# Two buffers for the row numbers of a token dispatch in a transformer block with routed experts

**Trace summary.** How to read it: one execution, slowest core, us unless ns; L and a number is a source line. 1 busy time by engine, 2 the same in 40 slices (tenths; PEclk the granted TensorE clock), 3 DMA queues, 4 the chain that set the end, 5 groups by cost and what they waited for, 6 DMA issues and landing times.

```text
span 1145.2 us, 23758 instructions
## 1 busy us (share of the span) xinstructions
PE 1061.7 (93%) x6256; PEld 778.2 (68%) x6257; DVE 574.0 (50%) x1750; ACT 375.8 (33%) x1015; POOL 542.8 (47%) x449
## 2 busy tenths in 40 slices
PE   3999999999999647979999999999999999999998
PEld 3776776777777314547777777777777777777755
DVE  3447676676566524324444444444444444444445
ACT  1444535535444200113333333333333333333310
POOL 2000536437347175204655656566565656665620
PEclk9999999999999777999999999999999999999999
DMA  5213547447347277325666666666666666666678
GB/s 182 89 56 107 167 120 220 132 130 222 123 132 234 74 223 215 120 69 88 102 101 102 103 100 107 102 101 101 101 102 102 101 104 101 104 102 101 93 194 287
DMA packets 140182, 146.41 MB, mean 128 GB/s; under 512 B 13462, under 2 KB 131958, under 8 KB 140150
## 3 DMA queue, kind: packets, MB, share of 16 engines
q0 software_dynamic: 41472, 54.65, 28.8%
q1 hardware_dynamic: 92096, 84.49, 26.3%
q10 hardware_dynamic: 6582, 6.85, 2.3%
HBM read 69.93 MB, written 76.01 MB: 127 GB/s over the span
## 4 chain that ended last, share of the span: by engine, by line
PE 54%; issue 1%; ACT 0%; DVE 0%
PE pb L1631 23%; PE pb L1641 18%; PE pb L1619 4%; PE pb L1651 4%; PE pb L1670 3%; PE pb L1685 2%; ACT xeT L1498 0%; DVE wgu L1591 0%; ACT sg L1511 0%
## 5 line engine op out<-in xcount | busy, mean ns | idle before, releaser
L1484 POOL DMA_INDIRECT acc_d<-ye,token x224 | 349.2, 1559 | 282.2 <-DMA acc_d<-ye,token 119.1
L1631 PE MATMUL pb<-wgu,xeT 128*128 x896 | 304.8, 461 | 2.2 <-ACT xeT L1498 2.2
L253 POOL DMA_INDIRECT rows_d<-xp,slots x192 | 186.3, 970 | 246.8 <-issue 167.4
L1641 PE MATMUL pb<-wd,hT 88*128 x896 | 234.5, 384 | 9.4 <-issue 9.4
L1631 PEld LDWEIGHTS pb<-wgu,xeT 128*128 128x128 f32 x896 | 170.6, 191 | 63.4 <-issue 3.6
L1511 ACT ACTIVATE sg<-pb 128x177 f32<-128x177 f32 x224 | 71.5, 319 | 383.8 <-PE pb L1631 383.8
L1641 PEld LDWEIGHTS pb<-wd,hT 88*128 88x128 f32 x896 | 152.1, 190 | 30.1 <-issue 16.6
L1548 DVE COPY token<-xp 128x1 uint32<-128x1 uint32 x224 | 34.4, 154 | 263.3 <-ACT sg L1511 255.3
L897 PE MATMUL pg<-xnT,wqk 128*128 128x256 f32 x512 | 118.1, 382 | 0.3 <-ACT xnT L536 0.3
L1537 DVE COPY ye<-pb 128x256 f32<-128x256 f32 x224 | 95.0, 424 | 42.8 <-PE pb L1641 25.1
L897 PEld LDWEIGHTS pg<-xnT,wqk 128*128 128x128 f32 x512 | 94.9, 190 | 17.4 <-issue 5.2
(11 more groups left out here) (201 smaller groups left out, 1054.2 us busy)
## 6 DMA issues: line engine op xcount, KB each, us to landing
xp<-rows_d SPq DMA_DIRECT2D x224, 128.5 KB, 2.4
wgu<-acc_d SPq DMA_DIRECT2D x16, 512.0 KB, 8.1
wgu<-in_L_ffn_gate_w SPq DMA_DIRECT2D x16, 352.0 KB
wgu<-in_L_ffn_up_w SPq DMA_DIRECT2D x16, 352.0 KB
wd<-in_L_ffn_down_w ACTq DMA_DIRECT2D x2, 2816.0 KB
rows_d<-pad_row SPq DMA_DIRECT2D x8, 514.0 KB, 11.5
xt<-in_L_attn_x SPq DMA_DIRECT2D x16, 256.0 KB, 3.1
xr<-in_L_attn_x SPq DMA_DIRECT2D x16, 256.0 KB, 3.9
```

The lines of the kernel that those rows point to most:

```text
L253: pool.indirect_dma_start(R["rows_d"][:, :], bass.IndirectOffsetOnAxis(ap=R["slots"][:, b * ST + t, k:k + 1], axis=0), R["xp"][p][b][:, t, ...
L1484: pool.indirect_dma_start(acc_d[s % 2][:, :], bass.IndirectOffsetOnAxis(ap=token[s][:], axis=0), ye[z][:], None, compute_op=ALU.add).then_ ...
L1631: ins = nc.tensor.matmul(pb[:, 2 + p, 0:WIDE], xeT[p][:, k, :], wgu[:, bass.ds(e, 1), k, :].rearrange("p o c -> p (o c)"), start=(k == 0), ...
L1641: ins = nc.tensor.matmul(pb[:, 6 + p, 0:D], hT[p][:, k, :], wd[0:MH, bass.ds(e, 1), k, :].rearrange("p o d -> p (o d)"), start=(k == 0), s ...
```

**Timings so far.**

- median of three runs: 1147.65 us (1146.11 to 1149.48)
- profiled execution: 1147.26 us, of which the span of the trace is 1145.2 us
- TensorE matmuls busy: 1061.7 us, 93% of the span
- VectorE busy: 574.0 us, 50%
- GpSimd busy: 542.8 us, 47%
- ScalarE busy: 375.8 us, 33%
- dispatch transfers on GpSimd (L253): 192, 186.3 us busy, 970 ns each

**Task.**

```python
x = x + attention(layernorm(x))              # causal linear attention, 16 heads
xf = layernorm(x)
scores = sigmoid(xf @ w_router)              # [4096, 32]
sfc = scores + corr_bias
# the best 4 of 8 groups, by the sum of each group's two best
masked = where(group_mask, sfc, -inf)
_, topk_idx = top_k(masked, 6)
topk_w = take_along_axis(scores, topk_idx, axis=1)
combine = zeros((T, E)).at[arange(T)[:, None], topk_idx].add(topk_w)
eo = (silu(xf @ gate_w[e]) * (xf @ up_w[e])) @ down_w[e]     # for each expert e
routed = sum over e of combine[:, e] * eo[e]
shared = silu(xf @ sh_gate_w) * (xf @ sh_up_w) @ sh_down_w
out = x + routed + shared
```

**Change tried.** The buffer of the row numbers gets a second half, and each span writes and reads the half of its parity. Before it writes the row numbers of span j, VectorE waits until span j - 2 has landed, where it waited for span j - 1. The count `dispatched` starts at 2 instead of 1, and the waits that protect the token tiles `xp` are counted anew, with the same meaning. The dispatch is split in two: `rows_out` issues the transfers, and `dispatch` also waits for them to land. In phase_b GpSimd calls `rows_out` for the last two spans, so it doesn't wait between them.

```diff
--- before.py
+++ after.py
@@ -45,6 +45,7 @@
 NBLK = T // SP_TOK
 LATE = 3
 FREE = 1
+SETS = 2
 HEADROWS = 32
 
 ROUTE_LINKS = 19
@@ -121,7 +122,7 @@
         slot = sb("slot", [P, NB, E])
         slotm = sb("slotm", [P, NB, E])
         stop8 = sb("stop8", [P, NB, 8])
-        slots = sb("slots", [P, NB, 8], U32)
+        slots = sb("slots", [P, 2, NB, 8], U32)
 
         tri = sb("tri", [P, P], BF16)
         onesb = sb("onesb", [P, P], BF16)
@@ -160,7 +161,7 @@
     eng.sem_inc(passed, 1)
 
 
-def routing(nc, dve, R, pr, j):
+def routing(nc, dve, R, pr, j, p):
 
     k0 = 0
 
@@ -218,8 +219,8 @@
             ins = nc.vector.max(R["stop8"][:, n, :], R["slotm"][:, n, :])
         step(ins)
         for b in range(B):
-            dve.wait_ge(R["dispatched"][b], FREE + j)
-        nc.vector.tensor_scalar(R["slots"][:], R["stop8"][:], -1.0, None, ALU.add).then_inc(R["slots_made"], 1)
+            dve.wait_ge(R["dispatched"][b], SETS + j - 1)
+        nc.vector.tensor_scalar(R["slots"][:, p], R["stop8"][:], -1.0, None, ALU.add).then_inc(R["slots_made"], 1)
         nc.vector.tensor_tensor(R["next_row"][:], pr[:, NB * E:(NB + 1) * E], R["next_row"][:], ALU.add)\
           .then_inc(R["rank_read"], 1)
         dve.wait_ge(R["slots_made"], j + 1)
@@ -243,7 +244,7 @@
     ins.then_inc(R["rank_ready"], 1)
 
 
-def dispatch(pool, R, j, p):
+def rows_out(pool, R, j, p):
 
     apart(pool, R["slots_made"], j + 1, R["passed"])
     for b in range(B):
@@ -252,8 +253,13 @@
             for k in range(TOPK):
                 pool.indirect_dma_start(
                     R["rows_d"][:, :],
-                    bass.IndirectOffsetOnAxis(ap=R["slots"][:, b * ST + t, k:k + 1], axis=0),
+                    bass.IndirectOffsetOnAxis(ap=R["slots"][:, p, b * ST + t, k:k + 1], axis=0),
                     R["xp"][p][b][:, t, :], None).then_inc(R["scattered"][b], 16)
+
+
+def dispatch(pool, R, j, p):
+
+    rows_out(pool, R, j, p)
     for b in range(B):
         apart(pool, R["scattered"][b], 16 * ST * TOPK * (j + 1), R["dispatched"][b])
 
@@ -455,9 +461,11 @@
 
         @block.gpsimd
         def _(pool):
-            for free in (*xt_turned, *x2_made, *x2nT_stored, *x2_stored, *dispatched, *x2nT_made, score_made,
+            for free in (*xt_turned, *x2_made, *x2nT_stored, *x2_stored, *x2nT_made, score_made,
                          rank_read, *oT_made):
                 pool.sem_inc(free, FREE)
+            for free in dispatched:
+                pool.sem_inc(free, SETS)
             n = 0
 
             def link(ins):
@@ -601,8 +609,7 @@
             def residual_normal(i, p, first):
                 act.wait_ge(x2_shift, i + 1)
                 for b in range(B):
-                    if not first:
-                        act.wait_ge(dispatched[b], FREE + i - 1)
+                    act.wait_ge(dispatched[b], SETS + i - 1)
                     for t in range(ST):
                         nc.scalar.activation(xp[p][b][:, t, 0:D], x2[b][:, t, :], ACT.Identity,
                                              bias=shift2[:, b, t:t + 1], scale=rstd2[:, b, t:t + 1])\
@@ -774,8 +781,7 @@
 
             def row_ids(i, p, first):
                 for b in range(B):
-                    if not first:
-                        dve.wait_ge(dispatched[b], FREE + i - 1)
+                    dve.wait_ge(dispatched[b], SETS + i - 1)
                     nc.vector.tensor_copy(xp[p][b][:, :, D:ROW].bitcast(I32),
                                           ids[:, bass.ds((L // P) * b + ST * i, ST)].unsqueeze(2))\
                       .then_inc(id_made[b], 1)
@@ -783,7 +789,7 @@
             def one_span(i, p, first, last):
 
                 add_bias, group_scores, pick_groups, pick_experts, find_rows = (
-                    [lambda: None] * 5 if first else routing(nc, dve, R, pr, i - 1))
+                    [lambda: None] * 5 if first else routing(nc, dve, R, pr, i - 1, 1 - p))
                 if not last:
                     input_stats(i + 1)
                 mask_scores(i, 0)
@@ -1208,8 +1214,8 @@
             link(pool.iota(jj_i[:], pattern=[[P, 2]], base=0, channel_multiplier=1))
             link(pool.memset(onesE[:], 1.0))
             link(pool.memset(cnt[:], 0.0))
-            dispatch(pool, R, NSPAN - 2, 0)
-            dispatch(pool, R, NSPAN - 1, 1)
+            rows_out(pool, R, NSPAN - 2, 0)
+            rows_out(pool, R, NSPAN - 1, 1)
             for b in range(B):
                 pool.wait_ge(R["scattered"][b], 16 * ST * TOPK * NSPAN)
 
@@ -1282,7 +1288,7 @@
 
 
             add_bias, group_scores, pick_groups, pick_experts, find_rows = routing(
-                nc, dve, R, pb[:, 6, :], NSPAN - 1)
+                nc, dve, R, pb[:, 6, :], NSPAN - 1, 1)
             add_bias()
             group_scores()
             pick_groups()
```

**Effect.**

| | before | after |
|---|---|---|
| median (four runs each) | 1148.47 us (1146.11 to 1149.48) | 1135.54 us (1131.72 to 1137.28) |
| span of the profiled execution | 1145.2 us | 1129.7 us |
| first stage, attention | 397.8 us | 398.5 us |
| second stage, shared expert | 111.9 us | 95.5 us |
| third stage, routed experts | 635.5 us | 635.7 us |

What follows compares the result with a forecast made beforehand. The prediction took TensorE to set the pace in the shared-expert stage, its shortened wait then ending with ScalarE's third sigmoid. Sum: 1147.65 - 15.2 = 1132.4 us, 8 times in 10 between 1128.5 and 1137.0.

Steps and rivals of the forecast that it cites:

- The cause: Shared-expert stage: VectorE waits 23.75 us for the previous dispatch before the last span's row numbers; 412.4 instead of 436.12.
- the seven earlier spans: VectorE's row numbers before the last span: counted as six spans, following their inputs at once, nothing expected there.
- two dispatches in flight: Strongest way to the other side: last 24 issues 2.75 us instead of 1.27, landing at 502, about 1152 us; slower given 0.02.
- only part of TensorE's 23.45 us wait returns: Shared-expert stage: ScalarE's third sigmoid at 420.69 ends the wait; down product at about 422.8 instead of 437.95, 15.2 us earlier.
- The clock: Down product's restart after a gap of some 8 us: clock probably still low (8.09 us against 5.36 later), nothing counted.
- The landing: Last dispatch lands at about 466, close to SyncE reaching the routed rows at 465; hardly a new limit.
- the 6 us of the prediction: Time for the last dispatch to land after GpSimd's last issue ends at about 460: some 6 us.
- the routed stage only starts earlier: Routed experts, all TensorE: the stage only starts earlier; no term for it in the sum.
- the 15.2 of the sum: The only term of the sum: down product 15.2 us earlier, taken off 1147.65 us.

**Why the prediction was right, and where it was off.**

**The cause.** VectorE no longer stands before the row numbers of the last span until the dispatch before it has landed. It did so for 23.75 us (it wrote them at 436.12 us of the execution), with the hidden tile that TensorE needed behind it in its order; with two buffers it writes them at 413.40, and the shared-expert stage is 16.4 us shorter. In the seven earlier spans (the prediction counted six) there was no such wait to remove: VectorE stood for 1.6 us in all ahead of their row numbers. With the two buffers alone, GpSimd still waiting for the landing, the kernel took 1133.7 us, against 1136.07 us for the whole change and 1149.94 us for the kernel before on the same chip. With GpSimd's wait taken out alone and one buffer it took 1145.79 us against 1146.95: nothing. That two dispatches in flight would slow the last 24 issues to 2.75 us each did not happen: they still started 1.27 to 1.28 us apart.

**That only part of TensorE's 23.45 us wait returns.** The prediction put the new end of TensorE's wait at ScalarE's third sigmoid, held by the issue of the down weights, and the down product at 422.8 us. It started at 422.62, after a wait of 7.32 us. That the two agree to 0.2 us is in part luck: the stage began 0.7 us later than in the profile before, and the weights' issue took 12.35 us instead of 13.40; in a second profile of the changed kernel it took 13.67 us, and the product started at 424.50. With the second half of the weights issued by SyncE instead, that product started at 414.57 without a wait; the same edit on the kernel before left it at 438.26. So the two waits ran side by side, and the change uncovered the second. With that half issued about 20 us later on ScalarE, behind the third sigmoid of the second block, the issue took 0.30 us and the wait was gone: the kernel took 1122.82 us against 1146.95 for the kernel before. The Trainium skill, "DMA: Bandwidth & Descriptors", section "Issuing engines are not separate DMA queues", says that another issuing engine saves only the sequencer's time for starting a transfer, "usually small relative to the DMA itself". Here it was not small: the second issue held ScalarE for 12 to 14 us in each profile that had both halves of the weights issued by it one after the other.

**The clock.** It was expected to be low again at the restart, and was: the granted clock was 0.70 while the down product ran behind 7.32 us without matmuls (between the levels of 1.2 and 2.4 GHz), and its matmuls took 7.69 us, against 8.09 before and 5.46 where no wait preceded them. The 0.4 us that this gave back were counted as nothing.

**The landing.** The landing of the last dispatch was put at about 466 us, close to becoming a limit. SyncE found it done at 464.61, 1.5 us after its store, the distance of before (478.81 to 480.35). So the landing took at most 3.2 us after the last issue ended at 461.4; the 6 us of the prediction, which the dispatch before had taken (430.0 to 436.1 us), were too many. Even with the landing later (rows read at 470.60 with GpSimd's wait put back) the stage ended in time: 95.8 us.

**The step that was off.** That the routed stage only starts earlier was mis-sized: the sum counted nothing for a change of its length. The median came out at 1135.54 us, 3.1 us above the 1132.4 forecast, though inside the range; the first profiled execution, at 1131.72 us, lay close to the forecast, and it is the fastest of its four. The shared-expert stage gave 16.4 us, more than the 15.2 of the sum; the median of the whole kernel fell by only 12.9 us, and by 13.9 in a later series of runs of both kernels.

The routed stage took 635.7 us in the first profile and 639.3 us in a second one of the same kernel. There the first 10 us of the stage, behind a wait of 2.32 us in TensorE's matmuls in both, ran at a granted clock of 0.54 instead of 0.83 and the next 10 at 0.94 instead of 1.00, and the stage's first product with the down weights came 2.4 us later. The rest of the 3.6 us fits short waits ahead of the later products with the down weights (10.6 us in all instead of 9.0), for which the profile names no cause. With the second half of the weights issued by SyncE the routed stage took 638.8 us although its entry was the short one: there these waits came to 12.0 us.

In the five profiles of kernels with two buffers the routed stage took 635.7 to 639.5 us, in the three with one 633.3 to 635.5 us, and the long entry stood in three of the five and in none of the three. This is few, and the kernel before spreads by itself (1144.38 to 1151.14 us in 13 runs): whether the change lengthens the routed stage, and how, stays open.

**What to carry to other kernels.**

When a wait is to be taken away, look for the next one that ends inside it: the gain goes only up to there (the wait of 23.45 us shrank by 16.1 here), and the brackets of the engine after next tell it. A wait that stands in an in-order engine ahead of unrelated work costs what stands behind it; a second buffer of 32 numbers a partition removed it, while the landing wait on the engine that issued the transfers cost nothing here. Before a long transfer is issued on an engine that also computes, see whether one from the same queue is still on its way: 20 us later the same issue took 0.30 us.

**What the runs showed of the hardware.**

- The issue of a 2.8 MB load took 0.56 us as the first on ScalarE's queue, 12.35 to 13.67 us when it followed 3 us behind the first, and 0.30 us when it followed 23 us behind. On SyncE's queue the load's own issue took 0.60 us, and the 512 KB store after it 11.20 us. This fits a queue that holds its issuing engine while much is outstanding in it, and not the load's own shape; how much it takes was not measured. The Trainium skill, "DMA: Bandwidth & Descriptors", section "Queues, rings and completion order", has SyncE and ScalarE each own one row of queues, of which descriptors are consumed in order, and the transfer engines take turns between the rows. The runs agree: a store of SyncE landed 25.3 us after its issue with the weights ahead of it in SyncE's own queue; with both halves in ScalarE's queue the changed kernel's slowest store took 12.0 us.
- The same entry into the routed stage, behind the same 2.3 us without matmuls, was followed by either of two lengths at the low clock (a mean granted clock of 0.83 or of 0.54 to 0.55 over the first 10 us); between two profiles of the changed kernel the longer one cost 2.4 us.
